# B, C and dt of a Mamba-2 block projected channel-wise, odd image pairs on the upper partitions, with another order of work and another first row

## The edit

B, C and dt become a seventh tile of the projection, with channels on partitions, in the three fp32r products like the others. The even image pairs lie on partitions 0 to 47 and the odd ones on 64 to 111, so the tile is 256 columns wide: each of the nine products is two matmuls of 256 columns, whose weights, padded with zeros, put the result on the lower or the upper partitions. ScalarE copies the tile out, and two transposes give dt by token; before, there were four transposes for B and C. The taps of this tile, its bias and the SiLU work on 112 x 256 elements instead of 48 x 512, and the transposes of B and C by token are two instead of four. The SiLU of C becomes two instructions.

The splitting of W_in goes from VectorE to ScalarE and GpSimd and its load behind the first two blocks of input, that of W_out behind the last; the last block comes in four parts. The first row is scaled and shifted by VectorE, one channel tile after the other; the memsets and copies that stood in for a row before the first are gone, with the taps that read them, and the last row leaves out the taps and the ScalarE instruction that prepared a row behind it. The lists of all five engines and the rotation of the four shared banks have a new order (the list of TensorE is shown, those of the others are left out).

```diff
-B0, C0 = 0, 32
+B0, C0, DT0 = 0, 32, 16
 BCP = C0 + NS
-WIN = 2 * DI
-NBC = 2 * NS + NH
+HALF, TOKH = 64, TOK // 2
+BCR, DTR = HALF + BCP, HALF + DT0 + NH
+WBC = 2 * DI + HALF
+WIN = WBC + BCR
...
+            for n in range(NBLOCK):
                 if n == 2:
-                    sp.wait_ge(s_wsplit, 2)
-                    sp.dma_start(wst[2], W_in[256:384, :]).then_inc(s_wst[2], 16)
-                    sp.wait_ge(s_wosplit, 2)
-                if n == 3:
+                    for k in range(2):
+                        sp.dma_start(wst[k], W_in[128 * k:128 * k + 128, 0:2 * DI]).then_inc(s_wst[k], 16)
+                    sp.dma_start(wtail, W_in[:, 2 * DI:].rearrange("(k p) n -> p k n", p=128)).then_inc(s_wtail, 16)
...
-                    sp.wait_ge(s_wsplit, 4)
+                if n == 12:
+                    sp.wait_ge(s_wsplit, KC + 3)
                     sp.dma_start(gmat, groups.rearrange("p (k j c) -> p k j c", k=KC, j=KC)).then_inc(s_grp, 16)
                 load_block(n)
+            sp.wait_ge(s_stat, B * (NBLOCK - 2))
+            sp.dma_start(wost, W_out.rearrange("(m p) n -> p m n", p=128)).then_inc(s_wout, 16)
...
+            for k in range(KC):
+                pool.wait_ge(s_whi, k + 1)
+                pool.tensor_tensor(win_lo[:, k, 0:2 * DI], wst[k], win_hi[:, k, 0:2 * DI].bitcast(F32), ALU.subtract).then_inc(s_wsplit, 1)
+            for n, (a, b, at) in enumerate(tails):
+                pool.wait_ge(s_whi, KC + n + 1)
+                pool.tensor_tensor(win_lo[:, :, at:at + b - a], wtail[:, :, a:b], win_hi[:, :, at:at + b - a].bitcast(F32),
+                                   ALU.subtract).then_inc(s_wsplit, 1)
...
             def scale_row(n):
-                if not n.exists():
+                if not n.exists() or n.first():
                     return
...
-            def take_bc(t):
+            def take_dt(t):
 
                 if not t.exists():
                     return
-                wait(act, "dtT_mm", t, 1)
-                wait(act, "cv_mm", t.back(1), 1)
-                src = bank_of("dtT", 0, t)[:, 0:PR * NBC].rearrange("p (a n) -> p a n", a=PR)[:, :, 0:2 * NS]
-                act.activation(bctok[:, :, 0:64].rearrange("p a (s n) -> p a s n", s=2)[:, :, :, 0:NS],
-                               src.rearrange("p a (s n) -> p a s n", s=2), ACT.Copy).then_inc(sem["bct"], 1)
+                wait(act, "cv_mm", t, 1)
+                wait(act, "dtT_mm", t, 0)
+                act.activation(dtv[:, :], conv_bank(t, BC)[0:DTR, 0:TOKH], ACT.Copy).then_inc(sem["dtv"], 1)
...
             def begin_row(t, tile):
 
-                if not t.exists():
+                if not t.exists() or t.last():
                     return
                 o = 0 if tile == BC else tile + 1
                 wait(act, "tap", t, 6 * o + 6)
                 if tile == BC:
-                    act.activation(acc_bc[:, (t.parity + 1) % 2], conv_bank(t, BC)[0:BCP, :], ACT.Identity, bias=bcv_bc[:, 0:1],
+                    act.activation(acc_bc[:, (t.parity + 1) % 2], conv_bank(t, BC)[0:BCR, 0:TOKH], ACT.Identity, bias=bcv_bc[:, 0:1],
                                    scale=wcv_bc[:, 1:2]).then_inc(sem["bg"], 1)
                 else:
                     act.activation(acc[:, (t.parity + 1) % 2, tile], conv_bank(t, tile)[:, :], ACT.Identity,
...
+            for w in (win_hi, win_lo):
+                dve.memset(w[:, :, 2 * DI:WIN].bitcast(F32), 0.0).then_inc(s_init, 1)
+            dve.memset(S[:, :, :, :], 0.0)
+            for v in bcC:
+                last = dve.memset(v[:, :], 0.0)
+            last.then_inc(s_init, 1)
+            dve.wait_ge(s_init, 5)
...
-            dve.wait_ge(s_wsplit, 2 * KC)
-            for n in range(KC * NBLK):
+            stats = 0
+            for n in range(NBLOCK):
                 k, blk = n // NBLK, n % NBLK
-                dve.wait_ge(s_chunk[n % 3], 16 * (n // 3) + 16)
...
+            dve.wait_ge(s_gn, 2)
+            dve.wait_ge(s_xin, 16)
+            x0 = [xt[:, k].rearrange("p (b w) -> p b w", w=W) for k in range(KC)]
+            for k in range(KC):
+                s = gn_s[:, k].unsqueeze(2).to_broadcast([128, B, W])
+                dve.tensor_tensor(x0[k], x0[k], s, ALU.mult).then_inc(s_x0scaled, 1)
+            for k in range(KC):
+                dve.wait_ge(s_x0scaled, k + 1)
+                s = gn_t[:, k].unsqueeze(2).to_broadcast([128, B, W])
+                last = dve.tensor_tensor(x0[k], x0[k], s, ALU.add)
+                if k < KC - 1:
+                    last.then_inc(s_x0, 1)
+            last.then_inc(sem["xn"], 2)
+            dve.wait_ge(s_small, 16 * 15)
...
                     if k == 0 and t.back(1).exists():
                         last_row(t.back(1), tile)
                     return
+                if tile == BC and k < 2:
+                    wait(dve, "dtv", t, 1)
                 bank = conv_bank(t, tile)
                 if tile == BC:
-                    src, done, this = bank[0:BCP, :], acc_bc[:, (t.parity + 1) % 2], acc_bc[:, t.parity]
+                    src, done, this = bank[0:BCR, 0:TOKH], acc_bc[:, (t.parity + 1) % 2], acc_bc[:, t.parity]
+                    bias = bcv_bc[:, 0:1]
                     dst, weight = xc_bc[:, :], lambda ky, kx: wcv_bc[:, 3 * ky + kx:3 * ky + kx + 1]
                 else:
                     src, done, this = bank[:, :], acc[:, (t.parity + 1) % 2, tile], acc[:, t.parity, tile]
+                    bias = bcv[:, tile:tile + 1]
...
+                if t.first() and k < 6:
+                    if k == 1:
+                        wait(dve, "cv_mm", t, o + 1)
+                        dve.tensor_scalar(this, src, weight(1, 1), bias, ALU.mult, ALU.add).then_inc(sem["tap"], 2)
+                    elif k == 3:
+                        wait(dve, "tap", t, 6 * o + 2)
+                        left(a3, 1).then_inc(sem["tap"], 2)
+                    elif k == 5:
+                        wait(dve, "tap", t, 6 * o + 4)
+                        right(a3, 1).then_inc(sem["tap"], 2)
+                    return
+                if t.last() and k >= 6:
+                    return
...
                 return last
 
+            def project_halves(dst, par):
+
+                n = 0
+                for wt, xv in ((win_lo, xhi), (win_hi, xlo), (win_hi, xhi)):
+                    for k in range(KC):
+                        pairs = xv[:, par, k].rearrange("p (a f n) -> p f a n", f=2, n=128)
+                        for f in range(2):
+                            col = WBC - HALF * f
+                            last = pe.matmul(dst, wt[:, k, col:col + BCR], pairs[:, f], start=(n == 0), stop=(n == 6 * KC - 1))
+                            n += 1
+                return last
+
...
+                if o in (1, 2):
+                    wait(pe, "dtv", t, o - 1)
+                if tile == BC:
+                    last = project_halves(conv_bank(t, tile)[0:BCR, 0:TOKH].rearrange("p (a n) -> p a n", a=2), t.parity)
+                else:
+                    last = project(conv_bank(t, tile)[:, :], DI + 128 * tile, t.parity)
                 last.then_inc(sem["cv_mm"], 1)
...
-                        pe.matmul(bank[64 * i:64 * i + 64, 64 * p:64 * p + 64], bcB[:, tok], bcC[:, tok], start=True, stop=True)
-                for p in range(PR):
-                    at = 256 + BCP * p
-                    last = pe.transpose(bank[:, at:at + BCP], xc_bc[:, 128 * p:128 * p + 128], cst[0:BCP, IDENT:IDENT + BCP])
+                        tok = slice(128 * (p // 2) + 64 * i, 128 * (p // 2) + 64 * i + 64)
+                        pe.matmul(bank[64 * i:64 * i + 64, 64 * p:64 * p + 64], xc_bc[:, tok], bcC[p % 2][:, tok], start=True, stop=True)
+                for a in range(PR // 2):
+                    at = 256 + 128 * a
+                    last = pe.transpose(bank[:, at:at + BCR], xc_bc[:, 128 * a:128 * a + 128], cst[0:BCR, IDENT:IDENT + BCR])
...
-            def bc_channels(t):
-
+            def dt_tokens(t):
                 if not t.exists():
                     return
-                wait(pe, "bct", t, 1)
-                wait(pe, "tapb", t, -2)
-                for p in range(PR):
-                    last = pe.transpose(conv_bank(t, BC)[:, 128 * p:128 * p + 128], bctok[:, p], ident)
-                last.then_inc(sem["cv_mm"], 1)
-
-            def bc_dt_tokens(t):
-
-                if not t.exists():
-                    return
                 bank = wait_free(pe, t, "dtT", 0)
-                wait(pe, "xn", t, 2)
-                for p in range(PR):
-                    for k in range(KC):
-                        last = pe.matmul(bank[:, NBC * p:NBC * p + NBC], xt[:, k, 128 * p:128 * p + 128], wbc[:, k], start=(k == 0), stop=(k == KC - 1))
+                wait(pe, "dtv", t, 1)
+                settle(pe)
+                for a in range(PR // 2):
+                    last = pe.transpose(bank[:, 128 * a:128 * a + DTR], dtv[:, 128 * a:128 * a + 128], cst[0:DTR, IDENT:IDENT + DTR])
```

(253 more changed lines are left out.)

224 lines of the change are left out of this document (106 added, 118 removed), and 19 rows, old and new, of the table FILLS.

## The computation

```python
# x: (8, 64, 64, 384), C = 384, d_inner = 768, 12 heads of 64, state 16, chunk = one image row of 64
h = group_norm(x, groups=32)                         # statistics over an image's rows and columns
zxbcdt = h.reshape(B, L, C) @ W_in                   # 768 z, 768 x_inner, 16 B, 16 C, 12 dt
z, xBC, dt = zxbcdt[..., :768], zxbcdt[..., 768:1568], softplus(zxbcdt[..., 1568:] + dt_bias)
xBC = silu(depthwise_conv3x3(xBC, W_conv) + b_conv)
x_inner, Bs, Cs = split(xBC, (768, 16, 16))
y = ssd_chunks(x_inner * dt, -exp(A_log) * dt, Bs, Cs, chunk=64)   # Y_diag + Y_off, state from chunk to chunk
y = layer_norm(y + x_inner * D) * gamma + beta
out = x + (y * silu(z)) @ W_out
```

## Baseline

| what | before |
|---|---|
| measured time, median of 3 | 4280.39 us (4280.05 to 4280.48) |
| the profiled execution's own time, its span | 4276.6 us, 4274.7 us |
| busy over the span: TensorE, its weight loads, VectorE, ScalarE, GpSimd | 3972.1, 3394.3, 3975.5, 3319.1, 3529.8 us |
| stretch 420 to 4100 us (3680 us): TensorE, VectorE, ScalarE, GpSimd busy | 3625.5, 3526.3, 3050.1, 3244.8 us |
| stretch 160 to 240 us (80 us): TensorE, VectorE busy | 39.0, 59.5 us |
| stretch 4160 to 4275 us (115 us): TensorE, VectorE busy | 80.1, 28.0 us |
| chain that ended last, by engine | TensorE 67%, VectorE 15%, issue 9%, GpSimd 4%, ScalarE 3% |
| instructions: TensorE, VectorE, ScalarE, GpSimd | 44558, 7357, 5252, 2566 |

### Profiler output for the unedited kernel

How to read it: one execution, slowest core, us unless ns; L and a number is a source line. 1 busy time by engine, 2 the same in 40 slices (tenths; PEclk the granted TensorE clock), 3 DMA queues, 4 the chain that set the end, 5 groups by cost and what they waited for, 6 DMA issues and landing times.

```text
span 4274.7 us, 116348 instructions
## 1 busy us (share of the span) xinstructions
PE 3972.1 (93%) x44558; PEld 3394.3 (79%) x44558; DVE 3975.5 (93%) x7357; ACT 3319.1 (78%) x5252; POOL 3529.8 (83%) x2566
## 2 busy tenths in 40 slices
PE   0279999999999999999999999999999999999996
PEld 0268888888888888888888888888888888888886
DVE  8789999999999999999999999999999999999992
ACT  0068888888888888888888888888888888888884
POOL 0158898898889889888888988988898898889885
PEclk9989999999999999999999999999999999999998
DMA  9301111111111111111111111111111111111111
GB/s 393 136 20 39 39 39 40 38 39 46 39 38 39 39 39 39 45 40 37 41 39 39 39 44 35 41 42 38 39 39 41 36 41 44 39 39 39 40 29 34
DMA packets 115201, 213.40 MB, mean 50 GB/s; under 512 B 20064, under 2 KB 86496, under 8 KB 111584
## 3 DMA queue, kind: packets, MB, share of 16 engines
q1 hardware_dynamic: 114656, 205.97, 15.4%
HBM read 155.57 MB, written 50.33 MB: 48 GB/s over the span
## 4 chain that ended last, share of the span: by engine, by line
PE 67%; DVE 15%; issue 9%; POOL 4%; ACT 3%; DMA 1%; DVEq 0%; POOLq 0%; SPq 0%; ACTq 0%
PE shared L1118 18%; PE conv L1118 13%; PE shared L1157 10%; PE shared L1198 4%; PE shared L1208 4%; PE shared L1287 4%; PE ybank L1252 3%; PE ybank L1232 3%; PE shared L1265 3%; PE shared L1135 3%; DVE acc L839 2%; DVE yboth L787 2%; POOL S L448 2%; POOL R L405 2%; PE shared L1218 2%
## 5 line engine op out<-in xcount | busy, mean ns | idle before, releaser
L405 POOL TENSOR_TENSOR R<-dAs,cst 128x1024 fp32r<-128x1024 f32 x384 | 731.4, 1905 | 347.8 <-DVE sm L941 280.7
L839 DVE SCALAR_TENSOR_TENSOR acc<-conv,wcv,acc 128x504 f32<-128x504 f32 x1152 | 817.2, 727 | 51.3 <-ACT acc L608 27.2
L843 DVE SCALAR_TENSOR_TENSOR acc<-conv,wcv,acc 128x504 f32<-128x504 f32 x1152 | 817.0, 732 | 6.8
L474 POOL TENSOR_TENSOR yboth<-ya,yboth 128x512 f32<-128x512 f32 x384 | 496.1, 1292 | 79.8 <-ACT ya L547 79.4
L428 POOL TENSOR_TENSOR L<-L,G 128x512 f32<-128x512 f32 x384 | 493.7, 1292 | 3.2 <-ACT L L662 3.1
L967 DVE TENSOR_TENSOR yboth<-ybank,Xboth 64x512 f32<-64x512 f32 (+1 forms) x576 | 396.1, 688 | 103.3 <-PE ybank L1252 91.4
L481 POOL TENSOR_TENSOR ylo<-yboth,yhi 128x768 fp32r<-128x768 f32 x256 | 470.9, 1850 | 8.0 <-ACT yhi L556 8.0
L608 ACT ACTIVATE acc<-conv,bcv,wcv 128x512 f32<-128x512 f32 x384 | 297.2, 774 | 155.9 <-DVE acc L869 155.9
L1118 PE MATMUL conv<-xhi,win_lo 128*128 128x512 f32 x1152 | 369.7, 429 | 32.6 <-DVE acc_bc L843 13.4
L547 ACT ACTIVATE ya<-shared,bet,gam 128x512 f32<-128x512 f32 x384 | 299.2, 779 | 118.9 <-POOL yboth L474 78.3
L439 POOL TENSOR_TENSOR Xboth<-Xboth,dt 128x1024 f32<-128x1024 f32 x192 | 366.2, 1907 | 10.8 <-ACT Xboth L628 5.3
(11 more groups left out here) (131 smaller groups left out, 10634.6 us busy)
## 6 DMA issues: line engine op xcount, KB each, us to landing
xt<-in_x_channels_dram SPq DMA_DIRECT2D x64, 768.0 KB, 4.2
xres<-in_x_dram SPq DMA_DIRECT2D x512, 96.0 KB, 2.4
out_dram<-xres SPq DMA_DIRECT2D x512, 96.0 KB, 2.2
yboth<-in_x_channels_dram SPq DMA_DIRECT2D x8, 2048.0 KB, 9.8
acc<-in_x_channels_dram SPq DMA_DIRECT2D x8, 2048.0 KB, 9.7
Xboth<-in_x_channels_dram SPq DMA_DIRECT2D x8, 2048.0 KB, 9.7
yboth<-in_L_conv_W_in_dram SPq DMA_DIRECT2D x2, 790.0 KB, 9.1
Xboth<-in_W_out_dram SPq DMA_DIRECT2D x1, 1152.0 KB, 8.4
```

The lines of the kernel that those rows point to most:

```text
L405: pool.tensor_tensor(R[:, :, :, :].rearrange("p s h l -> p (s h) l"), a, tri.unsqueeze(1).to_broadcast([128, 16, W]), ALU.mult).then_inc(s ...
L474: pool.tensor_tensor(yz[:, m], ya[:, :], yz[:, m], ALU.mult).then_inc(sem["yp"], 1)
L839: return dve.scalar_tensor_tensor(out=a[:, :, 1:W], in0=s3[:, :, 0:W - 1], scalar=weight(ky, 0), in1=a[:, :, 1:W], op0=ALU.mult, op1=ALU.add)
L843: return dve.scalar_tensor_tensor(out=a[:, :, 0:W - 1], in0=s3[:, :, 1:W], scalar=weight(ky, 2), in1=a[:, :, 0:W - 1], op0=ALU.mult, op1=A ...
```

## Measured

Change in run time: +0.23%.

| | before | changed |
|---|---|---|
| measured time, median | 4279.93 us | 4289.52 us |
| ratio, 95% interval | | 1.0023 (1.0015 to 1.0030) |
| span of the profiled execution | 4274.7 us | 4287.7 us |
| row in the steady stretch | 62.48 us | 63.15 us |
| TensorE busy, idle in a row | 61.55, 0.93 us | 60.99, 2.16 us |

The change made the kernel 0.23% slower. A row is the distance between two ScalarE instructions that make the decays (one a row), as most of them have it; busy and idle are the shares of the stretch 1500 to 3500 us, times the row.

A forecast was written before the change was run, and what follows sets the result against it. TensorE was taken to bound a row of 62.5 us, with VectorE close behind. 4280 - 70 (rows) - 28 (start and missing taps) = 4182 us; likeliest 4190 us, range 4145 to 4240 us.

The forecast's parts named there:

- forecast of 4190 us: Whole kernel: likeliest time, set above the sum of 4182 us since some waits may come back elsewhere.
- A row was forecast 1.1 us shorter: Each row: 0.6 us less TensorE work plus 0.5 us fewer waits, times 64 gives 70 us less.
- TensorE's work: Each row: old projection and four transposes go, 18 matmuls and two transposes come; 0.6 us less after overlap.
- VectorE's work: Each row: eight taps of the tile fall from 0.72 to about 0.42 us each, 2.4 us less, off the bound.
- The start: Ahead of the rows: statistics end 13 us earlier, row 0 by channel tile saves 8, missing taps 7; 28 us together.
- The step that failed: TensorE's waits in each row: looser VectorE and the new order give back 0.5 of 0.9 us.
- the forecast's sum of 4182 us: Whole kernel: 4280 us less 70 us in the rows and 28 us for start and missing taps.
- The forecast's rival: Each row waits 1.5 us more, through the dt chain and a conv bank held longer; 4310 us, slower given 0.07.

## Afterwards

### Why the forecast of 4190 us was wrong

**Main cause.** The changed kernel has less work for TensorE and yet a longer row, 63.15 against 62.48 us, because TensorE stands 2.16 instead of 0.93 us a row. Its new list takes the first transposes of y right behind their layer norm (0.76 us of waiting a row) and the product of B, C and dt right behind the low part of x (0.70 us); the largest waits in the kernel before were 0.5 and 0.3 us. In the changed kernel the chain of work that ends last goes through both in each row, so both lie in one ring of dependences that closes once a row. In the kernel before, the product of B, C and dt read the scaled row itself and waited neither for its high nor for its low part.

That this ring sets the row of the changed kernel was shown by shortening it. With an addition in place of the power that GpSimd takes in the layer norm (0.2 instead of 1.0 us), the kernel fell from 4289.5 to 4244.1 us, 0.7 us a row. With bn_stats, an instruction that takes statistics, in place of two VectorE softplus steps ahead of the low part of x that had been held up beside GpSimd (0.4 instead of 2.8 us together), it fell to 4244.6 us. Each cut took away one of the two waits and left the other, and TensorE still stood about 1.5 us a row. A row was forecast 1.1 us shorter and came out 0.67 us longer, and the ring accounts for 0.7 of these 1.77 us. What a row would take with both waits gone, and what holds the remaining 1.0 us, was not measured.

**TensorE's work: right.** The forecast had 0.6 us less a row, 18 matmuls in 2.2 us. Measured were 0.56 us less of busy time, and 2.19 us for the 18 matmuls.

**VectorE's work: right in direction, too small.** The forecast had 2.4 us less a row; it was 3.4. The eight taps of the tile of B, C and dt fell from 0.72 to 0.47 us each, not to 0.42, which gave 2.0 us; the other 1.4 us came from the softplus and decay steps, 7.6 us a row before and 6.2 now, since fewer of them met GpSimd.

**The start: right in sum, by luck in its parts.** The forecast had 28 us for the start and the left-out taps of the first and last row; the decays of row 0 came 26.7 us earlier, and the end behind row 62 took 0.4 us less. The statistics were to end 13 us earlier and ended 3.7 us earlier: VectorE began them at 8.7 instead of 25.0 us, but then stood 11.3 us for blocks of input, and the last block in four parts cost 2.1 us more. From there to the first 512-column conv product 9.6 us were saved, with 8 forecast. From that product to the decays of row 0 it was 13.4 us, where the forecast had 7 for the taps of both rows.

**The step that failed: the new order and a freer VectorE give back 0.5 of the 0.9 us that TensorE waits in a row.** TensorE waited 1.23 us more a row instead. The forecast looked at the busy time of two engines and took a freer VectorE for fewer waits. VectorE did get freer, by 3.4 us a row, but in the 16 us between the first sums of y and the low part of x it is busy for 15.7 us, and this stretch lies in the ring. From row 0 to row 62, 68 us less were forecast and 40 us more came. These 108 us are all of the miss against the forecast's sum of 4182 us. The forecast's rival, a new order that makes a row wait 1.5 us more and ends at 4310 us, had the direction and nearly the size. It named the new product in the chain of dt, and that chain's wait for the low part of x is one of the two; it did not name the layer norm, and the conv bank that it also named is not among the waits. It was given 0.07.

**Hold-ups beside GpSimd are not the difference.** A short VectorE instruction that starts behind a GpSimd instruction can be held up by it (one of 48 columns took 1.9 instead of 0.2 us in the changed kernel). With all small softplus steps replaced by bn_stats, which kept its length beside GpSimd, the changed kernel took 4243.1 and the kernel before 4236.6 us: they lose 46 and 43 us to the hold-ups, and the changed one stays the slower. TensorE's idle time then still differed, 1.6 against 0.55 us a row. The hold-ups do explain much of what small moves in VectorE's list cost. With the subtraction for the low part of x moved ahead of a tap and seven short instructions the kernel took 4613.2 us, 7.8% above the kernel before, and the seven took 4.8 us more a row. With it moved behind one more tap it took 4423.6 us (3.4%), and the subtraction itself took 1.1 us longer. Letting the first transposes of y stand behind one conv product gave 4377.9 us (2.3%), and there the small steps were as long as before: TensorE waited for a copy that ScalarE's list has behind the readers of these transposes. Each of the three had been expected to shift the time by about 1%.

**Open.** How much of the loss is the new projection (whose product needs the low part of x) and how much the order around it was not separated. The projection was not tried in the old order: there the high part of the row can't be written before the z products of two rows back, which end behind the place where the old lists want B, C and dt.

### What to carry to other kernels

With in-order lists on five engines, ask of a new order which ring closes once an iteration and what stands in it; the busy share of the second engine says little. Here the forecast of TensorE's work held (0.56 us for 0.6) and that of its waits did not even have the sign: give a new order a chance of its own, in both directions, as large as all that the work can bring. Before a list is tuned by moving one entry, look at which short VectorE instructions would then start behind a GpSimd instruction.

### What the runs showed of the hardware

A VectorE instruction of 48 columns from SBUF takes 0.2 us, or up to 2.1 us when a GpSimd instruction began ahead of it. With the subtraction for the low part of x moved ahead, the cast of 16 columns took 1.08 us in the mean instead of 0.17. Taps that read PSUM kept their length (0.73 us in the kernel before, 0.74 in the changed one), and so did bn_stats (0.41 us with 256 columns in both, 0.20 with 48 in place of softplus steps). The Trainium skill, "SBUF — State Buffer", section "Who interferes with whom", says that a VectorE instruction with two SBUF inputs contends with a GpSimd instruction that reads SBUF, that the first to issue gets the shared ports for the whole instruction while the other blocks, and that "Issue order, not op shape, decides who blocks". The traces agree in both directions. In the kernel before with the layer norm's power replaced, a softplus step that began at 2023.70, behind a GpSimd instruction of 2023.01 to 2025.78, ended at 2025.84. In the changed kernel GpSimd's product R, begun at 2018.77 within the subtraction of 1.75 us that had begun at 2018.76, took 3.51 us instead of 1.91.

```profile
2018.77 3.51 POOL L430 TENSOR_TENSOR R<-dAs,cst 128x1024 fp32r<-128x1024 f32 x1 [2.66 <-PE shared L1303]
```

The size of the effect is what had not been expected: an instruction 0.8 us shorter on GpSimd made the kernel before 78 us slower, with the step of 48 columns 1.9 us longer and TensorE waiting 1.7 us a row behind it.
